# Four value products side by side, picked key sums and ten output products in an attention block

**Trace summary.** How to read it: one execution, slowest core, us unless ns; L and a number is a source line. 1 busy time by engine, 2 the same in 40 slices (tenths; PEclk the granted TensorE clock), 3 DMA queues, 4 the chain that set the end, 5 groups by cost and what they waited for, 6 DMA issues and landing times.

```text
span 1858.7 us, 51623 instructions
## 1 busy us (share of the span) xinstructions
PE 1737.3 (93%) x15344; PEld 1602.8 (86%) x15344; DVE 1409.2 (76%) x3646; ACT 781.9 (42%) x1878; POOL 738.7 (40%) x1909
## 2 busy tenths in 40 slices
PE   1999999993899999999999999999999999999996
PEld 1999999993788888888888888888888888888885
DVE  4888888883577777777777777777777777777773
ACT  2000000000455555555555555555555555555552
POOL 3343543453033434334343344343443433434344
PEclk8999999996899999999999999999999999999997
DMA  9789998966677777777767777777787777777751
GB/s 282 207 284 305 304 314 285 312 212 150 115 135 137 140 132 132 135 138 135 135 127 137 136 135 138 127 137 136 134 138 131 134 135 137 135 135 127 134 99 31
DMA packets 214780, 303.57 MB, mean 163 GB/s; under 512 B 47585, under 2 KB 203636, under 8 KB 204613
## 3 DMA queue, kind: packets, MB, share of 16 engines
q1 hardware_dynamic: 204686, 228.05, 63.4%
q10 hardware_dynamic: 6054, 38.54, 7.3%
q0 software_dynamic: 3984, 36.28, 5.1%
HBM read 126.49 MB, written 58.29 MB: 99 GB/s over the span
## 4 chain that ended last, share of the span: by engine, by line
PE 62%; DVE 7%; issue 3%; POOL 2%; ACT 1%; SPq 1%; DMA 1%; DVEq 0%; POOLq 0%
PE o_bank L869 14%; PE bank L809 10%; PE bank L853 8%; PE bank L841 6%; PE bank L790 5%; PE o_bank L879 3%; PE bank L818 3%; PE o_bank L790 3%; PE bank L829 2%; PE bank L830 2%; PE bank L831 2%; PE bank L924 2%; DVE neg_max L1084 2%; DVE x_lo L1171 2%; ACT probs L1011 1%
## 5 line engine op out<-in xcount | busy, mean ns | idle before, releaser
L1011 ACT ACTIVATE probs<-bank 99x396 f32<-99x396 f32 x768 | 383.5, 499 | 245.3 <-PE bank L853 245.0
L1084 DVE TENSOR_REDUCE neg_max<-bank 99x2 f32<-99x394 f32 x768 | 420.2, 560 | 87.4 <-PE bank L841 86.0
L321 PE MATMUL bank<-e_t,xt 128*128 128x192 f32 x2352 | 386.8, 328 | 40.7 <-DVE xt L407 21.6
L321 PEld LDWEIGHTS bank<-e_t,xt 128*128 128x128 f32 x2352 | 385.2, 191 | 41.9 <-DVE xt L407 22.7
L853 PE MATMUL bank<-q_st,k_st 98*99 98x198 f32 x1536 | 284.3, 266 | 9.4 <-DMA q_st<-max_rows 4.1
L869 PE MATMUL o_bank<-probs,vals 99*64 99x198 f32 (+1 forms) x3072 | 289.0, 336 | 0.5 <-issue 0.3
L841 PE MATMUL bank<-k_st,q_st 96*99 96x198 f32 x1536 | 271.0, 272 | 14.6 <-DMA k_st<-qk_lo 9.7
L1204 POOL TENSOR_TENSOR hb<-h,ffn_bias 99x384 f32<-99x384 f32 x128 | 128.5, 1004 | 356.6 <-DVE h L1135 356.6
L869 PEld LDWEIGHTS o_bank<-probs,vals 99*64 99x64 f32 (+1 forms) x3072 | 211.8, 137 | 48.5 <-issue 1.2
L853 PEld LDWEIGHTS bank<-q_st,k_st 98*99 98x99 f32 x1536 | 202.4, 166 | 56.9 <-issue 36.6
L407 DVE STREAM_TRANSPOSE xt<-x_t 128x256 f32<-128x256 f32 x588 | 214.9, 416 | 43.3 <-PE bank L321 42.8
(11 more groups left out here) (121 smaller groups left out, 3426.4 us busy)
## 6 DMA issues: line engine op xcount, KB each, us to landing
x_t<-in_x_dram ACTq DMA_DIRECT2D x26, 1344.0 KB, 19.3
x_t<-in_x_dram SPq DMA_DIRECT2D x26, 1344.0 KB, 21.9
q_st<-qk_hi SPq DMA_DIRECT2D x128, 198.0 KB, 4.0
k_st<-qk_hi SPq DMA_DIRECT2D x128, 198.0 KB, 4.5
xn_in<-xn_scratch SPq DMA_DIRECT2D x128, 148.5 KB
h_in<-h_scratch SPq DMA_DIRECT2D x128, 148.5 KB
h_scratch<-h_t POOLq DMA_DIRECT2D x13, 1344.0 KB, 18.4
xn_scratch<-xn_t POOLq DMA_DIRECT2D x13, 1344.0 KB, 9.1
```

What stands on the lines that cost most here:

```text
L321: last = pe.matmul(token_bank(p)[:, 0:D], xt[:, p, c // 3, c % 3, :], e_t[:, row_kind(t), col, c // 3, c % 3, :], start=c == 0, stop=c == 5)
L1011: nc.scalar.activation(probs[:, n.two, h, :, :], wide(T_BANK, TC), ACT.Exp).then_inc(exp_done, 1)
L1084: nc.vector.tensor_reduce(out=neg_max[:, n.two, :, h], in_=wide(S_BANK[h % 2], TC)[:, :, 0:NTOK], axis=AX_X, op=ALU.max, negate=True).then ...
```

**Old kernel.**

| | before |
|---|---|
| median of three runs | 1858.25 us (1857.5 to 1861.8) |
| profiled execution, its own time | 1860.42 us |
| profiled execution, span | 1858.7 us |
| TensorE busy over the span | 1737.3 us (93%) |
| VectorE busy | 1409.2 us (76%) |
| ScalarE busy | 781.9 us (42%) |
| GpSimd busy | 738.7 us (40%) |
| mean granted TensorE clock | 0.976 |

**Reference program.**

```python
x = concat.reshape(Bn, g, P, g, P, C).transpose(0, 1, 3, 2, 4, 5).reshape(Bn, g * g, P * P * C)
h = concatenate([cls_tok, x @ W + b], axis=1)

def attn(x):                      # x = layernorm(h)
    q, k, v = heads(x @ Wq.T), heads(x @ Wk.T), heads(x @ Wv.T)
    scores = einsum('bhqd,bhkd->bhqk', q, k) * HD ** -0.5
    scores = scores + (lam[None, :, None] * einsum('bhtd,hd->bht', q, anchor_h))[..., None]
    out = einsum('bhqk,bhkd->bhqd', softmax(scores), v)
    return out.transpose(0, 2, 1, 3).reshape(b, t, d) @ Wo.T

h = h + attn(layernorm(h))
x_int8 = clip(round(layernorm(h) / 0.02), -128, 127)
h = h + (x_int8 @ weight_t * 0.02 * 0.01 + bias)
```

**Patch.** Every head's values are now 32 columns, with no column of ones. Four heads' products go to four column groups of 32, the two other heads to the first two groups of a second tile. The sums over keys come from `key_sum`: the two key chunks of the probabilities are added element by element, heads 0 to 3 on GpSimd, 4 and 5 on VectorE, and a weight with one column of ones (`pick`) puts each head's sum into a row of groups three and four. A third row beside the maxima gives the pad token a score of -1e30, so that its probability is zero. The turned result has four transposes of 128. The output projection has five products per chunk: the low part of the second 64 features lies beside its high part in `a_mix`. The norm's factors leave out two operations and most waits. Orders change: the sixth score and exponential go behind the third projection block in even steps, the tokens' copy goes ahead of the third exponential, its low part ahead of the sixth maximum, and GpSimd's second addition waits for the parts of the maxima.

```diff
...
 EARLY = 8
+HEAD_AT = (0, 1, 4, 2, 3, 5)
...
+def pair_factors(nc, link, st, v, by_tile, half):
+
+    def issue(ins):
+        link(ins, False)
+
+
+    issue(nc.gpsimd.tensor_tensor(by_tile[:, :, 0:2], st[:, :, 1:3], st[:, :, 4:6], ALU.add))
+    link(nc.gpsimd.tensor_tensor(v[2], st[:, :, 1], st[:, :, 4], ALU.subtract))
+    issue(nc.gpsimd.tensor_tensor(v[3], v[2], v[2], ALU.mult))
+    issue(nc.gpsimd.tensor_scalar(v[4], v[1], 4.0 / D, 4.0 * LN_EPS, ALU.mult, ALU.add))
+    link(nc.gpsimd.tensor_scalar(v[7], v[0], -0.5, 0.0, ALU.mult, ALU.add))
+    link(nc.gpsimd.tensor_tensor(v[5], v[4], v[3], ALU.add))
+    link(nc.gpsimd.tensor_tensor(v[6], v[5], half, ALU.pow))
...
+
+
+    vals = tile("vals", [TC, NS, 2, H, HD])
+    pick = tile("pick", [TC, HG, HD])
...
-    o_t = tile("o_t", [OR, NS, HP, TP])
+    key_rows = tile("key_rows", [ST + 3, TP])
+    key_sum = tile("key_sum", [TC, NS, H, TP])
...
-    a_lo = tile("a_lo", [DC, NS, 2, TP], F32R)
+    a_mix = tile("a_mix", [DA, NS, 2, TP], F32R)
+    a_lo = tile("a_lo", [DA, NS, TP], F32R)
     h_in = tile("h_in", [TC, NS, 2, D])
...
                 for c in range(2):
-                    acc = bank[0:TC, c * D:(c + 1) * D]
-                    for ic in range(2):
-                        hi = a_hi[:, n.two, ic, c * TC:(c + 1) * TC]
-                        lo = a_lo[:, n.two, ic, c * TC:(c + 1) * TC]
-                        pe.matmul(acc, hi, wo_hi[:, ic, :], start=ic == 0, stop=False)
-                        pe.matmul(acc, hi, wo_lo[:, ic, :], start=False, stop=False)
-                        last = pe.matmul(acc, lo, wo_hi[:, ic, :], start=False, stop=ic == 1)
+                    tokens = slice(c * TC, (c + 1) * TC)
+                    hi, lo, mix = a_mix[:, n.two, 0, tokens], a_lo[:, n.two, tokens], a_mix[:, n.two, 1, tokens]
+                    pairs = ((wo_hi[:, 0, :], hi), (wo_lo[:, 0, :], hi), (wo_hi[:, 0, :], lo), (wo_hi[:, 1, :], mix),
+                             (wo_lo[:, 1, :], mix))
+                    for i, (weights, inputs) in enumerate(pairs):
+                        last = pe.matmul(bank[0:TC, c * D:(c + 1) * D], inputs, weights, start=i == 0,
+                                         stop=i == len(pairs) - 1)
                 return last
 
...
             def attend(n):
 
-                pe.wait_ge(exp_done, n.count(H, H))
+                def add_values(at, col, kc):
+                    h = HEAD_AT[at]
+                    kk = TC if kc == 0 else NTOK - TC
+                    pe.matmul(o_bank[at % 4 * HD:(at % 4 + 1) * HD, 0, col:col + TP], vals[0:kk, n.two, kc, h, :],
+                              probs[0:kk, n.two, h, kc, :], start=kc == 0, stop=kc == 1)
+
+                pe.wait_ge(exp_done, n.count(H, H - 1))
                 pe.wait_ge(v_done, n.count(1, 1))
-                if n.reuses(1):
-                    pe.wait_ge(norm_done, n.count(1, 0))
-                for p in range(HP):
-                    for kc in range(2):
-                        kk = TC if kc == 0 else NTOK - TC
-                        for half in range(2):
-                            h = 2 * p + half
-                            last = pe.matmul(o_bank[half * TW:(half + 1) * TW, p // 2, (p % 2) * TP:(p % 2 + 1) * TP],
-                                             vals[0:kk, n.two, kc, h, :], probs[0:kk, n.two, h, kc, :],
-                                             start=kc == 0, stop=kc == 1)
+                for kc in range(2):
+                    for at in range(4):
+                        add_values(at, 0, kc)
+                for j in range(HG):
+                    if j == 0:
+                        pe.wait_ge(exp_done, n.count(H, H))
+                        pe.wait_ge(pool_sums, n.count(2, 2))
+                    if j < 2:
+                        for at in (4, 5):
+                            add_values(at, TP, j)
+                    else:
+                        pe.wait_ge(dve_sums, n.count(1, 1))
+                    for side in range(2):
+                        to = (2 + side) * HD
+                        last = pe.matmul(o_bank[to:to + HD, 0, TP:2 * TP], pick[:, j, :],
+                                         key_sum[:, n.two, HEAD_AT[side * HG + j], :], start=j == 0, stop=j == HG - 1)
                 last.then_inc(av_done, 1)
 
             def turn_back(n):
 
-                pe.wait_ge(ot_done, n.count(2, 2))
+                pe.wait_ge(ot_done, n.count(1, 1))
                 for c in range(2):
-                    for p in range(HP):
-                        last = pe.transpose(o_bank[0:TC, c, 2 * TW * p:2 * TW * p + OR],
-                                            o_t[:, n.two, p, c * TC:(c + 1) * TC], ident[0:OR, 0:OR])
+                    for t in range(2):
+                        last = pe.transpose(o_bank[0:TC, 1, (2 * c + t) * TILE:(2 * c + t + 1) * TILE],
+                                            o_t[:, n.two, t, c * TC:(c + 1) * TC], ident[:, :])
                 last.then_inc(back_done, 1)
 
...
-                if has_c:
+                if has_c and (odd or not has_p):
...
                     project_block(MISC[2], p, 2)
+                    if has_c:
+                        score_t(c, 5)
...
                     last.then_inc(ff_done, 1)
                 if has_c:
-                    if has_b:
-                        pe.wait_ge(mrow_done, b.count(1, 1))
                     if has_e:
...
                     score_t(b, 1)
                 if has_c:
+                    if has_b:
+                        pe.wait_ge(mrow_done, b.count(1, 1))
...
 
                     pe.wait_ge(norm_done, c.count(1, 1))
...
-                if has_c:
+                if has_c and (odd or not has_p):
                     exps(c, 5)
                 if has_p and odd:
                     high(p, 1, MISC[0])
                 elif has_p:
                     high(p, 2, MISC[2])
+                    if has_c:
+                        exps(c, 5)
                 if has_c:
                     act.wait_ge(av_done, c.count(1, 1))
                     if c.reuses(NS):
                         act.wait_ge(back_done, c.count(1, 1 - NS))
-                    copy(o_t[:, c.two, 0:2, :], o_bank[0:OR, 0, 0:2 * TP].rearrange("p (a n) -> p a n", a=2), ot_done)
-                    copy(o_t[:, c.two, 2, :], o_bank[0:OR, 1, 0:TP], ot_done)
+                    copy(o_t[:, c.two, :, :], wide(o_bank[:, 0, :], TILE), ot_done)
                 if has_b:
                     exps(b, 0)
...
+                    copy(a_mix[:, c.two, :, :], wide(o_bank[:, 0, :], DA), ahi_done)
                 if has_b:
...
                         act.wait_ge(av_done, a.count(1, 1 - NS))
-                    copy(vals[:, a.two, :, :, 0:HD],
+                    copy(vals[:, a.two, :, :, :],
                          MISC[1][0:TC, 0:2 * D].rearrange("p (c h d) -> p c h d", c=2, h=H), v_done)
 
+            act.wait_ge(rows_made, 2)
+            copy(k_st[ST:ST + 3, :, :, :, :].rearrange("p a h s n -> p (a h s) n"),
+                 key_rows[ST:ST + 3, :].unsqueeze(1).broadcast_to([3, 2 * NP * H, TP]), ones_made)
             images(act, step)
...
 
+            def add_keys(n):
+                dve.wait_ge(exp_done, n.count(H, H))
+                if n.reuses(NS):
+                    dve.wait_ge(av_done, n.count(1, 1 - NS))
+                nc.vector.tensor_tensor(key_sum[:, n.two, 4:H, :], probs[:, n.two, 4:H, 0, :], probs[:, n.two, 4:H, 1, :],
+                                        ALU.add).then_inc(dve_sums, 1)
...
                     maxima(a, 1)
+                if has_c and not (has_p and not odd):
+                    add_keys(c)
                 if has_p and odd:
                     low(p, 0, MISC[2])
                 elif has_p:
                     low(p, 2, MISC[2])
+                    if has_c:
+                        add_keys(c)
                 if has_a:
                     maxima(a, 2)
...
                     dve.wait_ge(ln2_step, g.count(LN2_PER, LN2_PER))
-                    nc.vector.tensor_scalar(qx[:, g.two, :, :], qx[:, g.two, :, :], ACT_INV, MAGIC, ALU.mult,
+                    nc.vector.tensor_scalar(qx[:, g.two, :, :], qx[:, g.two, :, :], 2.0 * ACT_INV, MAGIC, ALU.mult,
...
 
                     dve.wait_ge(back_done, c.count(1, 1))
-                    heads = o_bank[0:TC, :, 0:H * TW].rearrange("p c (h w) -> p c h w", w=TW)
+                    heads = o_bank[0:TC, 1, :].rearrange("p (c h w) -> p c h w", c=2, w=HD)
                     inv = inv_sum[:, c.two, :, :]
-                    nc.vector.reciprocal(inv, heads[:, :, :, HD]).then_inc(sum_done, 1)
+                    nc.vector.reciprocal(inv.rearrange("p c (a j) -> p c a j", a=2), heads[:, :, H:H + 2, 0:HG])\
+                        .then_inc(sum_done, 1)
                     dve.wait_ge(sum_done, c.count(1, 1))
                     if c.reuses(NS):
                         dve.wait_ge(at_done, c.count(1, 1 - NS))
```

(133 more changed lines are left out.)

4 lines of the change are left out of this document (1 added, 3 removed).

**After the run.** The edit saved 5.7% of the run time.

| | before | after |
|---|---|---|
| median | 1858.65 us (4 runs, 1857.5 to 1861.8) | 1753.99 us (4 runs, 1752.96 to 1754.82) |
| ratio to before | | 0.9434, 95% interval 0.9418 to 0.9450 |
| span of the profiled execution | 1858.7 us | 1753.1 us |

The kernel became 5.7% faster, 104.7 us, or 0.82 us for each of 128 images.

The account below looks back on a forecast made before the run. TensorE was taken as the limit; 0.6 us an image (77 us) leaves its stream, VectorE's in-order waits give back a third, leaving 0.4 us (51 us): 1,808 us, between 1,768 and 1,852.

Parts of the forecast that it names:

- TensorE as the limit: In the stage where the change acts, TensorE bounds the time: busy 879.6 of 900 us, VectorE only 695.5.
- What leaves TensorE's stream: Work taken off TensorE by shorter value products, output products and turning back: together 0.6 us an image, 77 us.
- the value part: Value products and key sums on TensorE: 2.17 us in six rounds becomes 1.8 us in five, 0.36 us less.
- two output products: Two products of the output projection leave TensorE's stream at 0.09 us each, 0.18 us an image.
- turning back: Transposes of the result on TensorE: six take 0.52 us, four of 128 columns about 0.46, so 0.06 less.
- 36 instructions one after another: Value part's instructions go one every 0.09 us: 3.25 us, 1.1 more, kernel near 1,965 us; any slower outcome 0.15.
- 36 weight loads at 72 ns each: Smaller weight loads limit the value part at 2.6 us; the kernel ends nearly level or a little above.
- Waits "should give back a third": VectorE's in-order waits, for the sixth exponential and turned tokens, return a third, leaving 0.4 us an image, 51 us.
- the early start of four heads: Starting four heads before the sixth exponential removes only small stalls, as TensorE hardly idles; no size given.
- VectorE's load: VectorE gains about 0.4 us of work, going from 8.2 to about 8.7 us in a 10 us image.
- GpSimd "has room": GpSimd, busy 361 of 900 us, can take two added additions at about 1 us.
- the shorter norm as a cut of VectorE's wait: Shorter norm factors on GpSimd should cut the 76 us for which VectorE waits for it; cut not sized.

**Why the prediction was wrong, and what was right in it.**

I forecast 1,808 us with a range from 1,768 to 1,852, and the kernel took 1753.99 us against 1858.65: the direction was right, but the gain forecast was 51 us and the measured one 104.7, and the time lies below the range.

**TensorE as the limit: right.** It was busy for 98% of the stage before and for 99% after, at the full granted clock in both.

**What leaves TensorE's stream, forecast at 0.6 us an image or 77 us: right.** Forecast were 0.36 us for the value part, 0.18 for two output products and 0.06 for turning back. Measured from the chain of waits were 0.35 (2.17 to 1.82), 0.17 (1.08 to 0.91) and 0.08 (0.52 to 0.44): 0.60 us. This is the main cause of the outcome. The value part got shorter because four column groups run side by side where two did: a value matmul lasts 339 ns before and after, and rounds of them start 0.17 us apart before and after, but 24 instructions took twelve rounds of two and 36 now take ten, eight of them of four, and two rounds of 0.17 us are 0.34 of the 0.35. The Trainium skill, in "TensorE: Matmul & The Clock Gate", section "Part 3: Packing small matmuls — row/col tiling", says that the array can be addressed in tiles of 32 x 32 and that several small matmuls then run concurrently in it. The trace agrees, with four starting within 0.02 us. The same section says that matmuls start strictly in program order, without reordering. The runs here do not bear that out for the order as written in the kernel: with the products written two heads at a time, all heads' 99-row products still came ahead of the 98-row ones, and the time stayed at 1755.8 us.

**The slower outcomes, 36 instructions one after another (3.25 us) or 36 weight loads at 72 ns each (2.6 us): did not happen.** The value part takes 1.82 us. The 72 ns were misread as the length of one load: they are busy time over the number of loads, of which two ran side by side for 137 ns each. Now four run side by side for 110 ns each, and all four end before the next round of matmuls starts.

**Waits "should give back a third" of it, so 51 us in place of 77: this is the step that failed.** Nothing was given back; about 27 us came on top. I had counted VectorE's added work and its in-order waits. Of the new orders I had weighed only the early start of four heads, called small "as TensorE hardly idles", and the tokens' order stood in the sum at nothing. But before the change TensorE idled for 20.4 us in 900, and 15.7 us of that was one wait, at the first projection block for the low part of the tokens. The change puts the high copy ahead of the third exponential and the low part ahead of the sixth maximum. With this order alone in the kernel before, it took 1833.6 us, 26.6 less than before, and TensorE's idle time fell from 18.3 to 3.3 us of 800. With this order alone undone in the kernel after, it took 1794.1 us, 40 more. The sum is then 77 for the shorter stream and 27 for the order, 104 of 104.7 us. That close a sum is in part luck: the late sixth exponential costs 8 us (without it the kernel took 1745.6 us), and the token order is worth 40 us in the new kernel and 27 in the old. Counted an image, by the matmuls that pass in 800 us of the stage, the order gives 0.27 us (7640 to 7838) and the late sixth exponential takes 0.08 (8993 without it, 8920 with it). So 0.60 + 0.27 - 0.08 is 0.79 of the measured 0.82 us.

**VectorE's load, forecast from 8.2 to about 8.7 us an image: right in size.** It is 8.7 us, with the key sums at 568 ns where I had taken 360. But it gave no time back, since TensorE's 9.8 us stayed above it.

**GpSimd "has room", and the shorter norm as a cut of VectorE's wait: the room was misread.** I took it from GpSimd's busy share, 361 of 900 us. The share says nothing of the loop between the two engines: VectorE's maxima release GpSimd's second addition, that delays the norm, and the norm's result releases VectorE. With the long norm factors put back in the kernel after, this loop took 10.7 to 10.8 us an image and the kernel 1915.3 us, slower than before the change; in some images the granted clock also fell, to a mean of 0.97 in the stage. With the short ones alone in the kernel before it took 1857.1 us, 3 less than before. So the short norm brought no gain itself, but without it the change would have lost 57 us in place of winning 105.

**What stays open:** why the sixth exponential is better early; why the token order is worth 40 us in the new kernel, where in the old one it gave 34 by the stage's own pace and 27 in the whole run (its wait at the projection block is longer in the new one, 23.9 us in 800 with the order undone against 14.2 in the kernel before); and how much of the long norm's loss of 161 us comes from the lower clock and not from the loop, which explains about 115.

**What to carry to other kernels.**

When one engine is busy for 98% of a stage, look at what ends its remaining idle time before calling it small: here idle time of 2% was worth 27 us, it was mostly one wait, and reordering two other engines removed nearly all of it. Price a helper engine by the loop of waits that its work stands in, not by its busy share: two additions of 0.9 us on an engine that was 40% busy would have made the kernel 3% slower if its chain had not been cut in the same change. And narrow products of the same length can share TensorE: count the rounds, not the instructions. With all four column groups in use, half as many instructions more took two rounds fewer.

**What the runs showed of the hardware that was not expected.**

The start order of matmuls in different column groups did not follow the written order: first chunks of all four groups started before any second chunk, whichever was written first. In the kernel after, each float32 product is two instructions, and in the second tile the first instructions of the two value products, those of the two products that pick key sums, then the second ones start in turn, 0.17 us apart. Both fit column groups that advance by themselves. One more sign points to the chip: in the kernel after the first starts of the four groups lie 0.007 us apart each, but with two heads written at a time the third group starts 0.020 us after the second and stays that much later from round to round. That fits the two second-chunk products, which are written between them, being passed on in the order written. Whether the chip or the last step of the build sets the order of starts was still not told apart.

A round of two matmuls takes as long as a round of four, 0.17 us for 198 float32 columns, and four weight loads of 32 columns run side by side in 0.12 us.

On GpSimd an addition or a multiplication on two elements a partition takes 0.19 to 0.20 us, a power 0.70. Where the next operation waits for it, the starts lie 0.38 us apart (1007.36 and 1007.74); where it does not, 0.15 to 0.28 (1007.21 and 1007.36, 1007.74 and 1008.02).
